# A new plan of the work between the GRU steps of a fused FFN, GRU and FFN kernel

## The diff under test

The gate and up products of both FFNs are cut in pieces of 256 columns, spread with other lists. The input share is one matmul pair a gate half, one matmul a step from step 18 to 29, on two banks instead of three, in the order n, r, z; the r part is copied by VectorE, in the middle of steps 24 and 26. The first FFN reads the mask from selT directly, without GpSimd's copy to selblk. GpSimd dequantizes both halves before it does the multiplication with the layer norm's weight. The second half of the mask is transposed in steps 28 to 31 of block 0 and no longer ahead of step 0; the last products of the second FFN start after the first half of the transposes. Cut to its core:

```diff
-        gi_bank = [psA_bank[1], psA_bank[0], psB_bank[0]]
-        GI_PE = {22: (0, 1), 23: (1, 2), 24: (2, 3), 25: (3, 5), 26: (5, 6), 27: (6, 8), 28: (8, 9), 29: (9, 11), 30: (11, 12)}
-        GI_ACT = {24: 0, 26: 1, 27: 2, 28: 3, 30: 4, 31: 5}
+        gi_bank = [psA_bank[1], psA_bank[0]]
+        GI_ORDER = [4, 5, 0, 1, 2, 3]
+        GI_FIRST = 18
+        GI_ACT = {21: 0, 23: 1, 28: 4, 30: 5}
+        GI_DVE = {48: 2, 52: 3}
...
-        W1_STEP = [7, 8, 9, 10, 11, 12, 13, 14, 15, 16, 17, 18]
+        W1_STEP = [9, 10, 11, 12, 13, 16, 17, 18, 19, 20, 22, 24]
+        w1_bank = [(psA_bank if c < 5 else psB_bank)[c % 2] for c in range(12)]
+
+        mask_bank = [pk[0], psB_bank[1]]
...
-            def copy_mask(tile):
-                wait(pool, u0_ps, tile * 2)
-                nc.gpsimd.tensor_copy(selblk[:, :, :], selT[:, :, bass.ds(tile, 1), :].rearrange("p c k n -> p c (k n)")
-                                      ).then_inc(selblk_ok, 1)
...
-                pool.wait_ge(yc_ok, tile * 2 + (half + 1))
+                pool.wait_ge(yc_ok, tile * 2 + 2)
...
                     ffn0_scale(tile)
-                if ffn1:
-                    ln_weight(done, 0)
-                if ffn0:
                     ffn0_dequant(tile, 0)
                     ffn0_dequant(tile, 1)
-                    copy_mask(tile + 1)
                 if not ffn1:
                     return
+                ln_weight(done, 0)
                 ln_weight(done, 1)
...
-            F0_PE = dict(zip((0, 2, 3, 4, 5, 6, 7, 8), [(h, up, c) for h in range(2) for up in range(2) for c in range(KC)]))
-            Y_PE = {24: (0, 1), 26: (1, 2), 28: (2, 3), 30: (3, 4), 31: (4, 8)}
-            F1_PE = dict(zip(range(9, 17), [(h, up, c) for h in range(2) for up in range(2) for c in range(KC)]))
+            F0_PE = {0: (0, 3), 1: (3, 4), 2: (4, 6), 3: (6, 8), 4: (8, 11), 5: (11, 13), 6: (13, 16)}
+            F1_PE = {7: (0, 3), 8: (3, 6), 9: (6, 8), 11: (8, 11), 12: (11, 14), 13: (14, 16)}
+            X1_PE = {15: (0, 4), 16: (4, 10), 17: (10, 16)}
+            VT_PE = {21: (0, 2), 22: (2, 4), 23: (4, 6), 24: (6, 8)}
+            Y_PE = {25: (0, 1), 26: (1, 2), 27: (2, 3), 28: (3, 4), 29: (4, 5), 30: (5, 6), 31: (6, 8)}
...
+            def gate_up(q, ps, lhsT, wT):
+
+                half, sub, c = q // 8, q // 2 % 2, q % 2
+                return nc.tensor.matmul(ps[:, 256 * sub:256 * sub + 256], lhsT, wT[:, c, 512 * half + 256 * sub:512 * half + 256 * sub + 256],
+                                        start=(c == 0), stop=(c == KC - 1))
...
                 if u in F0_PE:
-                    half, up, c = F0_PE[u]
-                    ps, wT, done = (psA_bank[1], w0uT, u0_ps) if up else (psA_bank[0], w0gT, g0_ps)
-                    if c == 0:
-                        if half:
-                            pe.wait_ge(inter_ok if up else gs0_ok, tile * 4 + 2)
-                        elif not up:
-                            pe.wait_ge(selblk_ok, tile + 1)
-                    mm = nc.tensor.matmul(ps, selblk[:, c, :], wT[:, c, 512 * half:512 * half + 512],
-                                          start=(c == 0), stop=(c == KC - 1))
-                    if c == KC - 1:
-                        mm.then_inc(done, 1)
...
+                    for q in range(*F0_PE[u]):
+                        if q == 0:
+                            pe.wait_ge(selT_ok, 2 if tile < 4 else 4)
+                            wait(pe, gi_ok, tile * 4)
+                        if q == 8:
+                            pe.wait_ge(gs0_ok, tile * 4 + 2)
+                        if q == 12:
+                            pe.wait_ge(inter_ok, tile * 4 + 2)
+                        up = q // 4 % 2
+                        mm = gate_up(q, psA_bank[up], selT[:, q % 2, tile, :], w0uT if up else w0gT)
+                        if q % 4 == 3:
+                            mm.then_inc(u0_ps if up else g0_ps, 1)
+                if u in (13, 14):
+                    if u == 13:
+                        pe.wait_ge(iq_ok, tile * 2 + 1)
+                    for c in range(2) if u == 13 else range(2, 8):
+                        if c == 4:
+                            pe.wait_ge(iq_ok, tile * 2 + 2)
+                            if ffn1:
+                                pe.wait_ge(x1k_ok, tile - 1)
+                        mm = nc.tensor.transpose(psB_bank[c // 4][:, 64 * (c % 4):64 * (c % 4) + 64].bitcast(BF16),
+                                                 iq[:, c * P:(c + 1) * P], identb[:, :])
+                        if c % 4 == 3:
+                            mm.then_inc(iqT_ps, 1)
+                if u in X1_PE:
+                    if u == 15 and tile == 0:
+                        pe.wait_ge(w0t_ok, 12)
+                    if u < 17:
+                        pe.wait_ge(iqT_ok, tile * 2 + (u - 14))
+                    for q in range(*X1_PE[u]):
                         hc, c = q // 8, q % 8
-                        mm = nc.tensor.matmul(psB_bank[1][:, hc * P:(hc + 1) * P], w0dT[:, c, hc * P:(hc + 1) * P], iqT[:, c, :],
+                        mm = nc.tensor.matmul(psB_bank[0][:, hc * P:(hc + 1) * P], w0dT[:, c, hc * P:(hc + 1) * P], iqT[:, c, :],
                                               start=(c == 0), stop=(c == IC - 1))
                         if c == IC - 1:
...
             def pe_gi(u, nblk, npar):
 
-                if u in GI_PE:
-                    for q in range(*GI_PE[u]):
-                        m, c = q // 2, q % 2
-                        if q == 0:
+                if 0 <= u - GI_FIRST < 12:
+                    j, c = (u - GI_FIRST) // 2, (u - GI_FIRST) % 2
+                    m = GI_ORDER[j]
+                    if not c:
+                        if j == 0:
                             pe.wait_ge(x1_ok, nblk + 1)
-                        if not c and m < 2 and nblk == 1:
-                            pe.wait_ge(w1t_ok, 12)
-                        if not c and m < 2 and nblk > 1:
-                            pe.wait_ge(hg_ok if m else hu_ok, nblk * 4 - 4)
-                        if not c and m == 2 and nblk > 1:
-                            pe.wait_ge(vqT_ok, nblk * 2 - 2)
-                        if not c and m >= 3:
-                            pe.wait_ge(gi_ok, nblk * 6 + (m - 2))
-                        mm = nc.tensor.matmul(gi_bank[m % 3][:, P * (m // 3):P * (m // 3 + 1)], wih[:, c, m * P:(m + 1) * P],
-                                              x1buf[:, npar, c, :],
-                                              start=(c == 0), stop=(c == KC - 1))
-                        if c:
-                            mm.then_inc(gi_ps, 1)
-
-            def pe_ffn(u, blk, dpar):
+                            if nblk == 1:
+                                pe.wait_ge(w1t_ok, 5)
+                        if j < 2 and nblk > 1:
+                            pe.wait_ge(hg_ok if j else hu_ok, nblk * 4 - 4)
+                        if j in (2, 3):
+                            pe.wait_ge(gi_ok, nblk * 4 + (j - 1))
+                        if j in (4, 5):
+                            pe.wait_ge(gid_ok, nblk * 2 + (j - 3))
+                    mm = nc.tensor.matmul(gi_bank[j % 2][:, P * (j // 2):P * (j // 2 + 1)], wih[:, c, m * P:(m + 1) * P],
+                                          x1buf[:, npar, c, :], start=(c == 0), stop=(c == KC - 1))
+                    if c:
+                        mm.then_inc(gi_ps, 1)
...
+                if u == 10:
+                    wait(pe, res_ok, blk)
+                    if not blk:
+                        pe.wait_ge(selT_ok, 4)
+                    for c in range(KC):
+                        mm = nc.tensor.transpose(psB_bank[1][:, c * P:(c + 1) * P], x1buf[:, dpar, c, :], ident[:, :])
+                    mm.then_inc(x1k_ps, 1)
+                if u in VT_PE:
+                    half = int(u > 22)
                     pe.wait_ge(vq_ok, blk * 2 + (half + 1))
-                    if half:
-                        pe.wait_ge(vqT_ok, blk * 2 + 1)
-                    for c in range(4 * half, 4 * half + 4):
-                        mm = nc.tensor.transpose(psB_bank[0][:, 64 * c:64 * c + 64].bitcast(BF16), vq[:, c * P:(c + 1) * P], identb[:, :])
-                    mm.then_inc(vqT_ps, 1)
+                    if u == 21:
+                        pe.wait_ge(x1k_ok, blk + 1)
+                    for c in range(*VT_PE[u]):
+                        mm = nc.tensor.transpose(psB_bank[1 - half][:, 64 * c:64 * c + 64].bitcast(BF16), vq[:, c * P:(c + 1) * P], identb[:, :])
+                    if u in (22, 24):
+                        mm.then_inc(vqT_ps, 1)
                 if u in Y_PE:
-                    if u == 24:
-                        pe.wait_ge(vqT_ok, blk * 2 + 2)
                     for c in range(*Y_PE[u]):
-                        mm = nc.tensor.matmul(psB_bank[1][:, 0:H], vqT[:, c, :], w1dT[:, c, :], start=(c == 0), stop=(c == IC - 1))
+                        if c % 4 == 0:
```

(139 more changed lines are left out.)

130 lines of the change are left out of this document (52 added, 78 removed).

## What the kernel has to compute

```python
def reference(x, fside, cond, ...):                      # x is 4 x 256 x 256
    adj = softmax(x) * (fside * cond) / sqrt(256); diagonal = -inf
    mask = ones at the 2560 largest entries of each of the 4 matrices
    x = x + mx_linear(silu(mx_linear(mask, w_gate)) * mx_linear(mask, w_up), w_down)  # first FFN, I = 1024
    # mx_linear: activations and weights in blocks of 32, rounded to a small float format
    h = cond                                              # GRU over the 256 time steps of x
    for t in range(256):
        gi, gh = x[:, t] @ W_ih + b_ih, h @ W_hh + b_hh
        r, z = sigmoid(gi_r + gh_r), sigmoid(gi_z + gh_z)
        h = (1 - z) * tanh(gi_n + r * gh_n) + z * h;  hs[:, t] = h
    g = silu(bit_linear(hs, w_gate)) * bit_linear(hs, w_up)   # second FFN: 8-bit rows, ternary weights
    return x + bit_linear(rms_norm(g, ln_weight), w_down)
```

## Where the time went without the edit

| what | value |
|---|---|
| profiled execution: its own time, its span | 633.32 us, 631.5 us |
| TensorE, VectorE, ScalarE, GpSimd busy | 75%, 72%, 50%, 16% |
| chain that ended last: TensorE, VectorE, ScalarE | 48%, 30%, 13% |
| granted TensorE clock from the GRU's first step | 0.5 of full speed |
| first matmul of step 0 | 170.06 us |
| two neighbouring steps, one piece of 512 columns between them | begin at 297.51 and 299.10 us |
| last block's history ready, last DMA issue | 606.62 us, 627.75 us and later |
| last tile: second transposes of vq begin, w_down product begins, ends | 624.56, 625.83, 627.72 us |
| tile 0: mr, y8, yc, iq begin on VectorE, GpSimd, VectorE, GpSimd | 150.04, 151.94, 155.23, 155.77 us |
| tile 0: x1buf begins on VectorE | 161.48 us |

### Its profile

The page is one execution under the profiler, slowest core; times in us unless marked ns, Lnnn a source line. Parts: engine busy times, 40 slices in busy tenths (PEclk is TensorE's granted clock), DMA queues, the critical chain, the costliest instruction groups (busy, mean ns, idle before and its releaser), DMA issues.

```text
span 631.5 us, 24051 instructions
## 1 busy us (share of the span) xinstructions
PE 472.3 (75%) x9613; PEld 362.7 (57%) x9613; DVE 457.5 (72%) x2295; ACT 318.4 (50%) x1589; POOL 99.9 (16%) x241
## 2 busy tenths in 40 slices
PE   2000566653788998999899899989989998978761
PEld 2000444431666865786687588668758866965631
DVE  5999999999488568657856865885686588457642
ACT  4159666636357345545454454554545445444532
POOL 3140000004103003200600320060032005001112
PEclk9999999999955555555555555555555555555555
DMA  8204200000000000000000000000000000000000
GB/s 313 121 1 133 68 2 1 2 2 0 1 4 2 3 4 2 4 9 6 4 3 12 3 4 11 4 3 4 11 4 3 12 3 4 3 12 2 4 9 8
DMA packets 8327, 12.55 MB, mean 20 GB/s; under 512 B 764, under 2 KB 6936, under 8 KB 8216
## 3 DMA queue, kind: packets, MB, share of 16 engines
q1 hardware_dynamic: 8072, 10.50, 4.9%
q10 hardware_dynamic: 144, 0.52, 0.3%
HBM read 9.98 MB, written 1.05 MB: 17 GB/s over the span
## 4 chain that ended last, share of the span: by engine, by line
PE 48%; DVE 30%; ACT 13%; issue 6%; POOL 2%; DMA 1%; SPq 0%; DVEq 0%; ACTq 0%; POOLq 0%
PE pk L890 30%; PE psA L804 6%; DVE hit L1040 5%; DVE hpart L1286 4%; DVE pk L1281 3%; ACT rrow L623 3%; PE psB L804 2%; ACT w_d L496 2%; ACT wq L496 2%; DVE sg L1054 2%; PE psB L847 2%; PE psB L783 2%; PE psA L761 2%; DVE low L1047 1%; ACT zrow L625 1%
## 5 line engine op out<-in xcount | busy, mean ns | idle before, releaser
L890 PE MATMUL pk<-hpart,whi 128*128 128x4 f16 (+1 forms) x5120 | 227.2, 168 | 0.0
L890 PEld LDWEIGHTS pk<-hpart,wlo 128*128 128x128 f16 x3072 | 147.9, 106 | 123.6 <-DVE hpart L1286 120.2
L890 PE MATMUL pk<-hpart,wlo 128*128 128x4 f16 x3072 | 188.0, 169 | 39.9 <-DVE hpart L1286 23.9
L890 PEld LDWEIGHTS pk<-hpart,whi 128*128 128x128 f16 x5120 | 195.9, 104 | 0.0
L1281 DVE TENSOR_TENSOR_SCAN pk<-rrow,pk 128x24 f32<-128x24 f32 x256 | 54.2, 212 | 98.3 <-ACT rrow L623 88.4
L623 ACT ACTIVATE rrow<-pk 128x8 f32<-128x8 f32 x256 | 46.2, 181 | 134.5 <-PE pk L890 129.2
L688 PE MATMUL psA<-onesb,hit 128*128 128x1 bf16 x512 | 33.8, 171 | 58.0 <-DVE hit L1040 54.6
L625 ACT ACTIVATE zrow<-pk 128x8 f32<-128x8 f32 x256 | 46.4, 181 | 59.7 <-PE pk L890 59.7
L1286 DVE TENSOR_TENSOR_SCAN hpart<-zrow,pk 128x24 f16<-128x24 f32 x256 | 51.9, 203 | 33.6 <-ACT pk L627 33.1
L688 PEld LDWEIGHTS psA<-onesb,hit 128*128 128x128 bf16 x512 | 23.5, 107 | 64.4 <-issue 51.3
L1291 DVE TENSOR_TENSOR hpart<-pk,hpart 128x8 f16<-128x8 f32 x256 | 44.3, 173 | 8.9
(11 more groups left out here) (225 smaller groups left out, 800.8 us busy)
## 6 DMA issues: line engine op xcount, KB each, us to landing
w_g<-in_L_ffn_w_gate_dram SPq DMA_DIRECT2D x2, 1024.0 KB, 5.7
w_u<-in_L_ffn_w_up_dram SPq DMA_DIRECT2D x2, 1024.0 KB, 6.9
w_d<-in_L_ffn_w_down_dram SPq DMA_DIRECT2D x2, 1024.0 KB, 7.7
xs<-in_x_dram SPq DMA_DIRECT2D x4, 256.0 KB, 5.6
out_dram<-res SPq DMA_DIRECT2D x32, 32.0 KB, 1.6
whh<-in_L_cond_W_hh_dram SPq DMA_DIRECT2D x1, 768.0 KB, 9.7
wih<-in_L_cond_W_ih_dram SPq DMA_DIRECT2D x1, 768.0 KB, 10.9
cond_bc<-in_cond_dram ACTq DMA_DIRECT2D x1, 512.0 KB, 4.9
```

The costliest lines, as they stand in the source:

```text
L890: mm = nc.tensor.matmul(o, lhsT, rhs, start=False, stop=(last is not None and k == KC - 1), skip_group_check=True)
```

## Measured

Run time went down by 4.4%.

The changed kernel takes 605.58 us (median of 4 runs, 605.09 to 605.82), the kernel before 633.59 us (633.14 to 633.95). The ratio is 0.9555, with a 95% interval of 0.954 to 0.957. The profiled execution took 605.58 us, with a span of 603.9 us.

The account below looks back on a forecast made before the run. The chain of GRU steps, not any engine's total, was taken as the bound. Savings of 20 us (blocks 1 to 6), 3 (block 0), 0.5 (block 7), 3.5 (ahead of step 0) and 1.5 (tail) sum to 28.5: 605.5 us, between 601 and 614.

Parts of the forecast that it names:

- blocks 1 to 6: GRU blocks 1 to 6: shorter waits between steps were to save 6 x 3.3 = 20 us.
- The feared way to a slower kernel: Packed VectorE slots hold hpart by 0.4 us in 12 more steps of 7 blocks, ending at about 639 us; slower 0.04.
- one float32 matmul takes about 0.28 us: TensorE, gaps between GRU steps: the assumed issue time of one input-share matmul.
- the sum of 0.49 us: TensorE gap of 0.72 us: one float32 matmul (0.28) and the down piece (0.21) together, claimed to fit.
- A part of the excess: A block's 3.8 us over 50.98 us; the 1.05 us gaps were read as two float32 matmuls and one down product.
- 2.3 us for ten such steps: Ten steps a block with overfull TensorE gaps lose about 2.3 us, nearly all of which was to go.
- The stall at yc: Steps 14 and 15: clamp yc takes 1.38 us beside GpSimd's layer norm multiplication; the 0.9 us loss was to go.
- the vmax reductions: VectorE's vmax reductions, later after the change, should no longer wait for GpSimd; no separate size given.
- The allowance for tight slots: GRU blocks: 0.5 us a block left as loss for tight slots.
- Block 0: The first GRU block was to save about 3 us.
- Ahead of step 0: Mask copy and half the selection leave tile 0's path: x1buf some 3 us sooner, step 0 about 3.5 us.
- The tail: After the last steps: the down product starts after the first half, worth 1.5 us.

## Afterwards

### Why the prediction was right, and where its steps were not

**The total and its place.** The forecast was 605.5 us, with 20 us from blocks 1 to 6; measured were 605.58 us and 21.2 us. The main cause of the outcome is that in blocks 1 to 6 the work laid between two GRU steps no longer holds the next step. A step with a free gap takes 1.59 to 1.60 us, so 32 take about 51.0; a block took 54.67 us and takes 51.13. Of these 3.5 us, 2.5 are from steps 22 to 31, where the input share, the transposes of vq and the down product stood, 0.7 from the stall at the clamp yc, and 0.4 from step 17. With the two input-share matmuls of a half gate laid into one gap, and nothing else changed, the changed kernel took 619.86 us (one run) and a block 53.25. The order inside the gap (610.60 us when reversed), the r copy on VectorE (609.69 us with it on ScalarE) and the pieces of 256 columns (611.41 us with 512) carry 4 to 6 us each in this plan. The feared way to a slower kernel, that the packed VectorE slots hold the new state by 0.4 us in 12 steps of a block, did not come: the longest step of block 2 is 1.66 us.

**A price that was wrong: one float32 matmul takes about 0.28 us.** The profile records one float32 matmul as two instructions (96 input-share matmuls, 192 records); the "x2" of 0.77 us in the timeline, from which the 0.28 comes, is a single product, and takes 0.55 to 0.57 us until the next instruction starts. The prediction read it as two products and halved it. One product and a small piece fill the gap of 0.72 us to within a few hundredths and do not leave 0.23 us free, as the sum of 0.49 us had it. This is why the order matters: in the other order the same gap takes 0.78 us, and every step with it lost 0.08 us. That the gap fits came true by less than a tenth of a microsecond, and by luck: the order that fits was not chosen for a reason that the prediction gives.

**A part of the excess was put on the wrong engine.** In the kernel before, the 1.05 us from the input share to the next step (322.52 to 323.57 us) was read as matmul time. It holds one product, 0.57 us, and the down product, which needs 0.21 us; the rest, 0.27 us, is the wait for ScalarE's copy of the r part, which ran from 322.99 to 323.43 us. With that copy back on ScalarE in the changed kernel, two steps a block took 1.85 us, and TensorE's idle time before them names the copy. The prediction counted VectorE's copies only as a risk; they were a part of the gain. Its 2.3 us for ten such steps also doesn't follow from its own figures: at 1.05 us against 0.72 they would lose 3.3. The ten steps are of several kinds and lost 2.5 us together.

**The stall at yc.** The prediction was that the clamp yc, 1.38 us long beside GpSimd's multiplication by the layer norm weight, would fall to 0.41 us, and the stall of 0.9 us a block with it. The clamp fell to 0.41 and 0.42 us; the stall was nearer 0.7 us, as steps 11 to 16 took 10.3 us and take 9.6. With GpSimd's old order alone put back the changed kernel took 609.68 us, 0.65 us more a block, and yc 1.38 us again. The prediction also said that the vmax reductions are later now and no longer wait for GpSimd. In blocks 1 to 6 of the kernel before they never waited for it, and only the first of the four is later, by one slot. What the new order needs is that yc comes two steps sooner, so that GpSimd is done 1.0 us ahead of the first vmax. With the new order and the old slots the kernel before became slower, 647.91 us: VectorE stood still for 3.17 us ahead of the first vmax in block 2, and one step took 4.65 us in each of blocks 1 to 6.

**A loss that the prediction did not name**, 0.4 us a block or 2.3 us in all: step 17 took 1.97 us, as ScalarE had the copy of iqT and the square in one gap and the r activation behind them came 0.38 us late. The changed lists have them in different steps. This is read from the timelines; no run put it back alone.

**The allowance for tight slots**, 0.5 us a block, was too large: 0.1 us is left over 51.0. This and step 17 are why blocks 1 to 6 gave 21.2 us and not 20.

**Block 0** was to save 3 us and saved 1.1. The prediction treated it like the others, but it also quantizes the second FFN's weights, with pieces of its own in each gap and slot. The timeline of block 0 in the changed kernel has a VectorE operation of that work (w1q, 0.41 us elsewhere) stretched beside GpSimd's y8, in the same pattern as yc: it ends 0.28 us after GpSimd's operation.

```profile
185.12 2.05 POOL L392 TENSOR_TENSOR y<-bigA,mrs 128x512 fp8e4<-128x512 f32 x2
...
186.24 1.21 DVE L1228 TENSOR_SCALAR w1q<-w1m 128x512 bf16<-128x512 f32 x1
```

Steps 11 to 14 of block 0 took 2.47, 1.87, 2.19 and 1.91 us, and most steps with four transposes of these weights beside an input-share matmul 1.89 us. The kernel before had such stretches in block 0 too (one w1q of 1.21 us and one yc of 1.10 us; now two w1q, of 1.21 and 1.06 us), so here the change did not take them away. This is read from the trace and was not tested by a run of its own.

**Ahead of step 0** the prediction was 3.5 us, and the scan of step 0 comes 2.6 us sooner. The profiled run of the changed kernel was 0.67 us late already at the operation that computes need, ahead of all changed work (138.17 against 137.50 us), so the changed part saved about 3.3 us in this pair of runs. Counted in the same way, a kernel with the same work ahead of step 0 (the one with the order in the gaps reversed) gives 2.5 us, so the term is known to about 0.8 us. The step that failed is x1buf: it was to come some 3 us sooner, and began at 160.25 instead of 161.48 us, 1.9 us sooner when counted from need. The rest was saved behind it. The timeline shows what ends last there now: VectorE's copies of the r part wait behind the selection and wlo, the last input-share products wait for them, and the weight means come behind those.

```profile
160.25 0.39 DVE L1208 TENSOR_TENSOR x1buf<-psB,bigE 128x256 f32<-128x256 f32 x1
...
163.37 1.75 DVE L1336 TENSOR_TENSOR wlo<-whh,whi 128x1536 f16<-128x1536 f32 x1
165.04 0.73 DVE L1217 TENSOR_SCALAR pk<-psA,gs,biasS 128x128 f32<-128x128 f32 x2
165.50 1.16 PE L810 MATMUL psA<-x1buf,wih 128*128 128x128 f32 x8 [1.02 <-DVE pk L1217]
...
167.25 0.25 PE L907 MATMUL pk<-hpart,wlo 128*128 128x4 f16 x4
```

**The tail** was to save 1.5 us and saved 2.3. Counted from the scan of step 255, the first vq came 17.08 us after it before the change and 16.14 us after: 0.9 us, which the prediction left out, and which the timelines put down to the new order of the sigmoid, the square and the vmax reductions (not tested by a run). The other 1.4 us are the down product, which started at 20.20 us and now starts at 17.91 us. The timeline of the changed kernel's tail has all eight transposes in a row and the product 0.64 us after the first vqT copy begins:

```profile
596.87 1.31 PE L860 MATMUL psB<-identb,vq 128*128 128x128 bf16 x8 [6.80 <-DVE vq L1281]
...
597.52 1.29 ACT L599 COPY vqT<-psB 128x512 bf16<-128x512 bf16 x2 [0.46 <-PE psB L860]
598.16 1.89 PE L867 MATMUL psB<-wq,vqT 128*128 128x256 bf16 x8
```

So it is luck that the total came out within 0.1 us of the forecast. Blocks 1 to 6 and the tail gave 2.0 us more than was forecast, block 0, block 7 and the time ahead of step 0 2.9 us less. And the forecast's terms add up to 28.5 us, which from 633.55 us would be 605.05 and not the 605.5 us that it names.

### What to carry to other kernels

When side work is laid into the gaps of a serial chain, price each gap by the distance from the start of its first piece to the chain's next instruction, and fill it up to the free gap (0.72 us here) and not over: the same work spread evenly took 605.58 us and bunched 619.86 us. Do the same for the other engines: two pieces of ScalarE in one gap cost 0.38 us. Try the order of the pieces in a gap, and put a copy that the chain's next step waits for on the engine that is free in the middle of the step. Before moving an operation of one in-order engine, look at the slots of the engines that wait for it: one such move alone cost 14.8 us.

### What the runs showed of the hardware

- The order of two independent pieces on TensorE changes their sum: a float32 matmul of 128 columns and then two bf16 transposes took 0.78 us until the next step's first matmul, the transposes first at most 0.72 us (the gap is that long with the transposes alone, so their sum may be a little less).
- A float32 matmul of 128 columns is two records in the profile. One took 0.57 us to the next instruction ahead of another piece, and at most 0.55 us as the last of its gap; two in a row took 0.85 to 0.99 us.
- In one stretch the record of the granted clock differed with no difference in time. The windows from 60 to 100 us, in which both kernels do the same work, are the first row for the kernel before (recorded clock 1.00, the level of 2.4 GHz) and the second for the changed kernel (0.51, nearly all at 1.2 GHz):

```profile
60.00:100.00 40.00, 23.51 (x320) 17.81 (x320) 37.90 (x141) 28.47 (x132) 0.00 (x0) 1.00 0.09 27
```

```profile
60.00:100.00 40.00, 23.51 (x320) 17.77 (x320) 37.89 (x139) 28.83 (x135) 0.00 (x0) 0.51 0.10 33
```

TensorE was busy for 23.51 us in both (256 matmuls of 1 column, 32 of 2 and 32 of 128; a record of the last took 310 ns in both), and two executions of the changed kernel with mean recorded clocks of 0.523 and 0.626 took 605.58 and 605.82 us. In the GRU steps, where most of the gain lies, the record is 0.50 in both kernels.
